# The upper half of the turned tokens shifted by a product, one copy, and another order of the bodies

**Profile.** How to read it: one execution, slowest core, us unless ns; L and a number is a source line. 1 busy time by engine, 2 the same in 40 slices (tenths; PEclk the granted TensorE clock), 3 DMA queues, 4 the chain that set the end, 5 groups by cost and what they waited for, 6 DMA issues and landing times.

```text
span 1904.3 us, 79576 instructions
## 1 busy us (share of the span) xinstructions
PE 1717.3 (90%) x29908; PEld 1238.0 (65%) x29908; DVE 1532.9 (81%) x3204; ACT 1538.2 (81%) x5065; POOL 1393.5 (73%) x1094
## 2 busy tenths in 40 slices
PE   4886799999999999999999999999999999999996
PEld 3554566666666666766666666666666666666675
DVE  3875778888888888888888888888888888888883
ACT  2553788888888888888888888888888888888883
POOL 1003877878878878788888788788787887887881
PEclk9796899999999999999999999999999999999998
DMA  5000111112111012111012110111210111210111
GB/s 165 12 1 3 33 36 28 29 30 70 44 33 33 22 33 66 44 33 33 22 33 66 47 39 24 33 44 44 55 33 22 33 46 43 55 33 22 41 29 35
DMA packets 53749, 73.59 MB, mean 39 GB/s; under 512 B 9504, under 2 KB 22970, under 8 KB 53568
## 3 DMA queue, kind: packets, MB, share of 16 engines
q1 hardware_dynamic: 52524, 71.66, 13.7%
q10 hardware_dynamic: 1172, 1.21, 0.2%
HBM read 21.46 MB, written 1.05 MB: 12 GB/s over the span
## 4 chain that ended last, share of the span: by engine, by line
PE 47%; ACT 29%; issue 17%; DVE 5%; POOL 1%; DVEq 1%; ACTq 0%; POOLq 0%
PE bank L1473 20%; ACT probs L744 15%; PE bank L1454 8%; PE bank L1556 5%; PE bank L1540 4%; PE bank L1513 4%; PE bank L1595 3%; DVE mx L1117 3%; ACT oT L762 3%; ACT L789 3%; PE bank L1582 3%; ACT sq L717 2%; ACT xp L723 2%; ACT qT L728 1%; DVE uT L1182 1%
## 5 line engine op out<-in xcount | busy, mean ns | idle before, releaser
L1473 PE MATMUL bank<-wqkv,xsT 128*128 128x512 f32 x1152 | 613.6, 622 | 76.2 <-DVE uT L1182 28.6
L744 ACT ACTIVATE probs<-bank,nb,rs 128x64 f32<-128x64 f32 x1536 | 611.8, 439 | 4.3 <-DVE nb L1125 2.5
L538 POOL TENSOR_TENSOR rs<-ss,neghalf 128x8 f32<-128x8 f32 x192 | 316.4, 1648 | 95.1 <-DVE ss L1111 84.8
L744 ACT ACTIVATION_READ_ACCUMULATOR probs<-bank,nb,rs 128x1 f32 x1536 | 368.0, 240 | 0.0
L526 POOL TENSOR_TENSOR qr<-rope_t,rope_u 128x512 f32<-128x512 f32 x192 | 249.9, 1301 | 140.7 <-ACT sq L717 140.7
L717 ACT ACTIVATE sq<-bank 128x512 f32<-128x512 f32 x384 | 233.8, 609 | 104.4 <-DVE rope_u L1099 102.2
L1097 DVE TENSOR_TENSOR rope_t<-bank,tabs 128x512 f32<-128x512 f32 x384 | 262.6, 684 | 68.5 <-PE bank L1473 68.3
L550 POOL TENSOR_TENSOR rs<-ss,neghalf 128x8 f32<-128x8 f32 x192 | 316.2, 1647 | 0.0
L1473 PEld LDWEIGHTS bank<-wqkv,xsT 128*128 128x128 f32 x1152 | 178.5, 191 | 187.8 <-issue 110.1
L1108 DVE TENSOR_REDUCE ss<-sq 128x16 f32<-128x1024 f32 x192 | 233.7, 1217 | 65.3 <-ACT sq L717 61.9
L533 POOL TENSOR_TENSOR k<-rope_t,rope_u 128x512 f32<-128x512 f32 x192 | 247.9, 1291 | 35.0 <-ACT sq L717 34.9
(11 more groups left out here) (153 smaller groups left out, 3194.9 us busy)
## 6 DMA issues: line engine op xcount, KB each, us to landing
xpT<-xp SPq DMA_DIRECT2D x384, 128.0 KB, 2.4
wqkv<-in_L_ffn_Wqkv SPq DMA_DIRECT2D x36, 256.0 KB, 3.0
wo<-in_L_ffn_Wo SPq DMA_DIRECT2D x24, 128.0 KB
ctx_g<-in_ctx SPq DMA_DIRECT2D x4, 512.0 KB, 5.4
w<-in_L_ffn_W SPq DMA_DIRECT2D x6, 341.0 KB, 2.9
mask_r<-in_mask_BxS_fk ACTq DMA_DIRECT2D x1, 1024.0 KB
out<-x SPq DMA_DIRECT2D x4, 256.0 KB, 3.3
w<-in_L_ffn_W SPq DMA_DIRECT2D x6, 128.0 KB
```

The lines of the kernel that those rows point to most:

```text
L538: pool.tensor_tensor(rs[:, par, g, 1, :], ss[:, g, 1, :], neghalf[:, :], ALU.pow).then_inc(k_norm, 1)
L744: ins = act.activation(probs[:, g, p, s, :], bank_s[s][:, c:c + SLOTS], ACT.Exp, bias=nb[:, g, p, s:s + 1], scale=rs[:, par, g, 0, h:h + 1 ...
L1473: pe.matmul(bank_a[b][:, :], xsT[:, d % 2, :], rhs, start=True, stop=True).then_inc(A_filled[b], 1)
```

**Timings so far.**

| | before |
|---|---|
| median of 3 runs | 1906.67 us (1903.31 to 1910.72) |
| profiled execution: its time, its span | 1906.06 us, 1904.3 us |
| PE busy, share of the span | 1717.3 us, 90% |
| weight loads (PEld) | 1238.0 us, 65% |
| DVE busy | 1532.9 us, 81% |
| ACT busy | 1538.2 us, 81% |
| POOL busy | 1393.5 us, 73% |

**Computes.**

```python
def shift_tokens(t):                 # the upper 64 columns come from the token before
    a, s = jnp.split(t, 2, -1)
    s = jnp.pad(s, ((0, 0), (1, 0), (0, 0)))[:, :-1]
    return jnp.concatenate([a, s], -1)

for i in range(6):                   # DIM 128, HEADS 16, DIM_HEAD 64, WINDOW 32
    x = attn_layer(shift_tokens(x), Wqkv[i], q_scale[i], k_scale[i], Wo[i]) + x
    x = ffn_layer(shift_tokens(x), ln_g[i], ln_b[i], W1[i], b1[i], W2[i], b2[i]) + x

def attn_layer(x, Wqkv, qs, ksc, Wo):
    q, k, v = jnp.split(x @ Wqkv, 3, -1)         # 1024 columns each, 16 heads
    q, k = rope(l2norm(q) * qs), rope(l2norm(k) * ksc)
    return local_attention(q, k, v) @ Wo         # softmax over this window of 32 and the one before

def ffn_layer(x, g, bln, W1, b1, W2, b2):
    a, gate = jnp.split(layernorm(x, g, bln) @ W1 + b1, 2, -1)      # 341 columns each
    return a * gelu(gate) @ W2 + b2
```

**Modification.** front_x, besides the transpose of xc, multiplies its upper 64 columns by the shift matrix, into partitions 64 to 127 of the same bank, over what the transpose put there. The first column comes out as zero from the matrix, so its memset is gone. copy_x then copies the bank in one activation.

The chunk m2 of the MLP and the MLP's output go to bank_o, which the attention's output has too, and no longer to bank_c; take_o makes PE wait for whoever reads bank_o last. bank_c keeps the projection and the shift of the MLP's tokens. The orders of the engines are changed, and the loop is cut at another point of the period (so the bodies run from -1 to 51, with the loop from 4 to 47). The core of the diff without the bodies:

```diff
@@ -251,11 +251,12 @@
         N_LDW = 16 * 12
         N_LDS = 16 * 4
 
-        T_ORDER = [("x", 1), ("q0", 0), ("p0", -1), ("k0", 0), ("q1", 0), ("n0", -4), ("n1", -4), ("p1", -1),
-                   ("k1", 0), ("x", 2), ("q0", 1), ("q1", 1), ("p0", 0), ("k0", 1), ("k1", 1), ("p1", 0)]
-
-        A_ORDER = [("v1", -1), ("q1", 0), ("k1", 0), ("o", -2), ("v0", 0), ("v1", 0), ("q0", 1), ("k0", 1),
-                   ("m0", -4), ("m1", -4), ("q1", 1), ("k1", 1), ("o", -1), ("v0", 1), ("q0", 2), ("k0", 2)]
+        T_ORDER = [("x", 0), ("q0", -1), ("p0", -2), ("k0", -1), ("q1", -1), ("k1", -1), ("p1", -2), ("q0", 0),
+                   ("x", 1), ("p0", -1), ("k0", 0), ("q1", 0), ("n0", -4), ("n1", -4), ("p1", -1), ("k1", 0)]
+        O_ORDER = [("out", -6), ("o", -3), ("o", -2), ("m2", -4)]
+
+        A_ORDER = [("m0", -6), ("m1", -6), ("q1", -1), ("k1", -1), ("o", -3), ("v0", -1), ("q0", 0), ("k0", 0),
+                   ("v1", -1), ("q1", 0), ("k1", 0), ("o", -2), ("v0", 0), ("v1", 0), ("q0", 1), ("k0", 1)]
 
         def on(q, d):
 
@@ -333,8 +334,8 @@
         XM_BODY = M_SETUP + len(X_PRO_M) + len(xm_turns(True, False)) - XM_STEP
         XT_END = XT_BODY + XT_STEP * (NG - 1) + len(xt_turns(False, True))
         XM_END = XM_BODY + XM_STEP * (NG - 1) + len(xm_turns(False, True))
-        Q_FIRST, Q_LAST = -1, 50
-        Q_LOOP = (3, 46)
+        Q_FIRST, Q_LAST = -1, 51
+        Q_LOOP = (4, 47)
         TR, AR = Ring(T_ORDER, XT_END), Ring(A_ORDER, 0)
 
         def due(engine, semaphore, n):
@@ -503,7 +504,6 @@
                 own(pool.memset(bq[32 * r:32 * r + 1, :], 1.0))
             pool.memset(neghalf[:, :], -0.5).then_inc(s_zero, 1)
             pool.wait_ge(s_zero, 1)
-            own(pool.memset(xsT[64:128, :, 0:1], 0.0))
             for m in (ident, ident_b, shift):
                 pool.memset(m[:, :], 0.0)
...
@@ -730,8 +730,7 @@
             def copy_x(q, d):
                 b = TR.bank("x", q, d)
                 act.wait_ge(T_filled[b], TR.after("x", q, d))
-                act.activation(xsT[0:64, d % 2, :], bank_t[b][0:64, 0:T], ACT.Copy)
-                act.activation(xsT[64:128, d % 2, 1:T], bank_t[b][64:128, 0:T - 1], ACT.Copy).then_inc(T_copied[b], 1)
+                act.activation(xsT[:, d % 2, :], bank_t[b][:, 0:T], ACT.Copy).then_inc(T_copied[b], 1)
 
             def softmax_exp(q, d, g, part):
                 t, par = 2 * q + d, d % 2
...
                     src = bank_a[b]
                 else:
                     act.wait_ge(mlp_c_filled, q + 1)
-                    src = bank_c
+                    src = bank_o
                 act.activation(uT[0:FS[c], c, :], src[0:FS[c], 2 * T:4 * T], ACT.Gelu,
                                bias=b1c[0:FS[c], 1, c, ds(layer, 1)]).then_inc(gelu_done, 1)
 
             def body(q):
...
@@ -1178,7 +1177,7 @@
                 layer = q // NP
                 dve.wait_ge(gelu_done, FC * q + MLP_ORDER.index(c) + 1)
                 b = AR.bank(f"m{c}", q, 0) if c < 2 else None
-                src = bank_a[b] if c < 2 else bank_c
+                src = bank_a[b] if c < 2 else bank_o
                 ins = dve.scalar_tensor_tensor(uT[0:FS[c], c, :], src[0:FS[c], 0:2 * T], b1c[0:FS[c], 0, c, ds(layer, 1)],
                                                uT[0:FS[c], c, :], ALU.add, ALU.mult)
                 if c < 2:
@@ -1189,7 +1188,7 @@
             def add_mlp(q):
                 dve.wait_ge(w2_done, q + 1)
                 dve.wait_ge(xmb_ready, q + 1)
-                dve.tensor_tensor(y[:, pair_of(q)], bank_c[:, 0:2 * D], xmb[:, :, :].rearrange("p b d -> p (b d)"),
+                dve.tensor_tensor(y[:, pair_of(q)], bank_o[:, 0:2 * D], xmb[:, :, :].rearrange("p b d -> p (b d)"),
                                   ALU.add).then_inc(y_new, 1)
                 if type(q) is int:
...
@@ -1460,7 +1459,10 @@
 
             def front_x(q, d):
                 pe.wait_ge(xc_ready, 2 * q + d + 1)
-                turns("x", q, d, [xc[:, :]])
+                b = TR.bank("x", q, d)
+                due(pe, T_copied[b], TR.before("x", q, d))
+                pe.transpose(bank_t[b][:, 0:T], xc[:, :], ident[:, :])
+                pe.matmul(bank_t[b][64:128, 0:T], xc[:, 64:128], shift[:, :], start=True, stop=True).then_inc(T_filled[b], 1)
 
             def products(q, d, name, rhs, chunks):
                 t = 2 * q + d
@@ -1518,12 +1520,33 @@
                 pe.wait_ge(P_normed, 2 * (2 * q + d) + g + 1)
                 turns(f"p{g}", q, d, [probs[:, g, p, :, :].rearrange("p s n -> p (s n)") for p in range(PG)])
 
+            def take_o(q, name, d):
+
+                i = next(i for i, (n, e) in enumerate(O_ORDER) if n == name and (e - d) % 2 == 0)
+                by, d0 = (d - O_ORDER[i][1]) // 2, 0
+                while True:
+                    i -= 1
+                    if i < 0:
+                        i, d0 = len(O_ORDER) - 1, d0 - 2
+                    n, e = O_ORDER[i]
+                    e += d0 + 2 * by
+                    if type(q) is not int or 0 <= 2 * q + e < TS:
+                        break
+                    if 2 * q + e < -4:
+                        return
+                if n == "o":
+                    pe.wait_ge(O_copied, 2 * q + e + 1)
+                elif n == "m2":
+                    pe.wait_ge(c_gated, q + e // 2 + 1)
+                else:
+                    pe.wait_ge(y_new, q + e // 2 + NP + 1)
+
             def attend(q, d):
 
 
                 par = d % 2
                 b = AR.bank("o", q, d)
-                due(pe, O_copied, 2 * q + d)
+                take_o(q, "o", d)
                 due(pe, A_read[b], 2 * AR.before("o", q, d))
                 for bt, n in TR.latest(["p0", "p1"], q, d):
                     pe.wait_ge(T_copied[bt], TR.after(n, q, d))
@@ -1547,7 +1570,8 @@
                 i, n = d % 2, INNER // P
                 if k == 0 and i == 0:
                     pe.wait_ge(w_ol, 64 * ((2 * q + d) // NB) + 64)
-                    pe.wait_ge(y_new, q + d // 2 + NP)
+                    pe.wait_ge(y_new, NP)
+                    due(pe, xn_ready, q + d // 2)
                 if k == 0:
                     pe.wait_ge(O_copied, 2 * q + d + 1)
                 if k == 2:
@@ -1577,7 +1601,8 @@
                     due(pe, A_read[b], 2 * AR.before(f"m{c}", q, 0))
                     dst, done = bank_a[b], A_filled[b]
                 else:
-                    dst, done = bank_c, mlp_c_filled
+                    take_o(q, "m2", 0)
+                    dst, done = bank_o, mlp_c_filled
                 for i in range(2):
                     ins = pe.matmul(dst[0:FS[c], 2 * T * i:2 * T * (i + 1)], w1[:, FI * i + P * c:FI * i + P * c + FS[c]],
                                     xnT2[:, :], start=True, stop=True)
@@ -1589,32 +1614,75 @@
                 pe.wait_ge(A_read[b0], 2 * AR.after("m0", q, 0))
                 pe.wait_ge(A_read[b1], 2 * AR.after("m1", q, 0))
                 pe.wait_ge(c_gated, q + 1)
+                take_o(q, "out", 0)
                 pe.wait_ge(w_2l, 32 * (q // NP) + 32)
                 for i in range(2):
                     for c in range(FC):
-                        ins = pe.matmul(bank_c[:, D * i:D * (i + 1)], uT[0:FS[c], c, T * i:T * (i + 1)], w2[0:FS[c], c, :],
+                        ins = pe.matmul(bank_o[:, D * i:D * (i + 1)], uT[0:FS[c], c, T * i:T * (i + 1)], w2[0:FS[c], c, :],
                                         start=(c == 0), stop=(c == FC - 1))
                 ins.then_inc(w2_done, 1)
 
             def body(q):
...
```

More of the change, by code:

```diff
@@ L561, in body @@
             def body(q):
+                if on(q, -1):
+                    add_k(q, -1, 0)
+                if on(q, -1):
+                    rsqrt_k(q, -1, 0)
+                if on(q, -1):
+                    scale_k(q, -1, 0)
+                if on(q, -1):
+                    rsqrt_q(q, -1, 0)
+                if on(q, -1):
+                    add_q(q, -1, 1)
+                if on(q, -1):
+                    add_k(q, -1, 1)
+                if on(q, -1):
+                    rsqrt_k(q, -1, 1)
+                if on(q, -1):
+                    scale_k(q, -1, 1)
+                if on(q, -1):
+                    rsqrt_q(q, -1, 1)
+                if on(q, 0):
+                    add_q(q, 0, 0)
                 if on(q, 0):
@@ L571, in body @@
                     add_q(q, 0, 1)
+                if on(q, 0):
+                    add_k(q, 0, 1)
                 if on(q, -4):
                     ln_rsqrt(q - 2)
-                if on(q, 0):
-                    add_k(q, 0, 1)
                 if on(q, 0):
@@ L585, in body @@
                     add_bias(q - 2)
[L586 to L605, removed]
             for q in range(Q_FIRST, Q_LOOP[0]):
@@ L793, in body @@
                 if on(q, -1):
+                    square(q, -1, 0, 1)
+                if on(q, -6):
+                    gelu(q - 3, 2)
+                if on(q, -6):
+                    gelu(q - 3, 0)
```

(180 more changed lines are left out.)

**Predicted.** No engine alone was taken to set the pace: PE waits for ACT and DVE a few times in each pair. Copy -13, product +5 and orders -17 summed to -25 us, 1882 us, range 1842 to 1920.

**Outcome.** Faster: a run takes 0.5% less time than it did.

| | before | after |
|---|---|---|
| median | 1906.67 us (7 runs, 1902.99 to 1910.72) | 1896.83 us (7 runs, 1893.37 to 1900.54) |
| ratio, 95% interval | | 0.995 (0.9936 to 0.9965) |
| profiled execution: its time, its span | 1906.06, 1904.3 us | 1900.54, 1898.7 us |
| pace: one pair in the steady part | 35.13 us | 34.77 us |
| the last four such intervals together | 117.5 us | 123.9 us |

The kernel is faster by 9.8 us, 0.5%, where 25 us had been forecast. The pace is the time between DVE's adds of the MLP's output (48 in a run), as the mean of the intervals from the third to the 43rd, which lie within 0.15 us of each other in either kernel. Over these 41 the 0.36 us make 14.8 us, another 2 come from the interval ahead of them, and the end gives 6.4 us back. The profiled execution of after was the slowest of its seven, and it reached its first q product 4.5 us later than that of before.

A forecast was written before the change was run, and what follows sets the result against it.

The forecast's parts named there:

- The copy's term: ACT's upper copy of xsT (L734) goes away, on the chain of waits once in a pair: 0.27 us, 13 us in all.
- The product's term: The shift product on PE costs what a same-size transpose does, 0.11 us, once in a pair on the path: 5 us back.
- The orders' term: PE's waits ahead of L1473's products, 1.1 us a pair: a third won net by new orders, 0.35 us a pair, 17 us.
- The rival: On shared bank_o attend waits for DVE's add, about 1 us lost a pair: 1931 us; slower by over 0.5% given 0.25.

**Why the forecast had the side right and the size wrong.**

**The main cause.** The change won 9.8 us and not 25, above all because the shift product costs PE 558 ns for each batch and not 110. With the product taken out the changed kernel takes 1870.6 us: 26 us are lost to it. With the product made 128 columns wide, and written beside the transpose instead of over it, it takes 1880.9 us: 16 of those 26 us come from its 64 columns between products that are 128 wide (or, as far as that run shows, from writing over the transpose), the other 10 from its two passes, the two matmul instructions of an f32 product.

**What bounds the pace: read rightly, but the terms were added as if each stood alone.** The prediction said that no engine sets the pace alone and that PE waits a few times in each pair. That holds, and it makes the parts depend on each other. With the old copies in two pieces, the product changes the pace of the new orders by 0.05 us a pair (35.05 and 35.11; 6 us by the medians, 1908.4 and 1914.4); with the single copy, by 0.60 (34.17 and 34.77; 26 us). PE's time counts most once ACT is relieved.

**The copy's term, -13 us: right in kind, too small.** The prediction took the duration of the copy that goes away, 0.27 us, once in a pair. On the new orders with the product, the copy in two pieces made the kernel about 18 us slower; on the old orders without a product the single copy made it 18 us faster. The trace shows why: with one copy the next activation starts 0.16 us behind the copy's start, with two pieces 0.57 to 0.61 us behind it, since the pieces don't overlap with their followers. Here an instruction's price is the distance between starts, not its duration. That the copy counts once in a pair was right: at the pair's other copy, between two gelus, the next gelu starts 0.60 us behind the copy's start with two pieces and with one alike, as long as there is no product.

**The product's term, +5 us: the step that failed.** The prediction priced the product as a transpose of the same size, 0.11 us (eight of them took 0.87 us in the chain of before). A transpose is one pass; an f32 product is two instructions, which the count of that row (x8 for eight transposes) and of the product rows (two for each) had shown. Then the product is 64 columns wide: the transpose ahead of it occupied PE for 203 ns in place of 109, its two passes 160 and 202 in place of some 110 each, and the next product but one started 0.1 us later still. By the Trainium skill, TensorEngine Tiling (Array Packing), Key Properties, changing the tiling mode drains TensorE. The trace agrees with it as far as it goes: 334 of the 558 ns went away when the product was made as wide as its neighbours, though that edit also moved what it writes. The trace of before speaks for the width at least behind the product: there the first pass of project behind the attention's 64 wide products, which write to other banks, takes 213 ns and the ones after it 112, and with the shift product ahead of it the same pass takes 213 ns as well. So this part of the price, 0.1 us, could be read before the change; how the other 0.23 us divide between the width and the writing over the transpose was not taken apart. Between the MLP's chunks the gelu started 1155 ns behind the copy's start in place of 598, so that product was paid in full there. Moved behind the MLP's chunks it cost as much (34.74 us a pair against 34.77), so it is PE's time and not the wait of one gelu that is paid.

**The orders' term, -17 us: not a number by itself.** With the old copies and no product the new orders took 1908.4 us, nothing won. With product and single copy the old orders took 1925.3 us and the new ones 1896.8, 28 us won. The reading behind the term was right only in part: the wait ahead of the q, k, v products fell from 19.4 to 2.8 us in 400 with the whole change. But the new orders alone brought it down to 8.9 us and won nothing, and the single copy alone, on the old orders, to 8.8 us with 18 us won: the length of that wait did not measure what was to be won. Read along one way through the measured kernels, the change is by the medians: single copy -17.9 us, product on top +36.6 us, new orders on top -28.5 us, together -9.8. So it was partly luck that the side was right: the product cost five to seven times its term (26 us on the new orders, 37 on the old), and the copy and the orders, both worth more than forecast, outweighed it.

**The rival.** The wait of the attention's output for DVE's add on the shared bank came, with 0.5 us in a pair (5.7 us in 400), and it stands in the chain of waits. It was not enough to turn the sign. The bank sharing was not tried by itself, so what it costs net stays open.

**The end.** The prediction said nothing of it. The last four intervals between the adds of the MLP take 123.9 us and not 117.5: 6.4 us given back. Part of this is read from the chain of waits of after: two of the final additions now stand on the path, ahead of the normalisation that PE waits for.

```profile
1805.23 0.42 DVE y L1191
1805.65 1.77 DVE x L1201 x2
...
1807.58 1.53 DVE probs L1138
```

In the chain of before no such addition stands at that place. With the orders alone the same four intervals take 121.7 us, and in each kernel with the new orders 121.6 us or more, against 117.5 to 120.1 us with the old ones. So the orders account for about 4 of the 6 us; the rest was not taken apart.

**What to carry to other kernels.**

Price a new instruction by a row of its own kind: the same number of passes, the same width as its neighbours, and from start to start with what stands around it. When work moves from one nearly full engine to another, ask what the receiving engine's time is worth after the move, not before it; two kernels with one part each tell less than the four combinations, and here the parts were worth +17.5 and 0 us alone and -10 together. A copy of 64 partitions was no cheaper on ACT than one of 128: from its start to the next start it took 0.27 us and the full one 0.16, and two of them with what follows took 0.57 to 0.61 us.

**What the runs showed of the hardware.**

- A 64 column wide f32 product of 128 columns between 128 wide ones takes PE 558 ns more from the transpose ahead of it to the second product behind it, the same product 128 wide (and beside the transpose, not over it) 224 ns more.
- In the kernel before, the first pass of a 128 wide product behind 64 wide ones takes 213 ns, the next one 112 ns.
- ACT starts the next activation, if that has nothing to wait for, 0.16 us behind the start of a copy of 128 x 128, while the copy itself lasts 0.35 us (or 0.27 us, with another activation behind it, in the kernel with the old orders and one copy). Behind a copy of 64 partitions it starts only when that one has ended. By the Trainium skill, ScalarE: Activation LUTs, What ACT_TABLE_LOAD costs, activations back to back overlap by about 93 ns. The trace agrees for the activation ahead of the copies (xp ended 0.10 us behind the start of the first piece), but not for the pieces of 64 partitions, which overlap by nothing, nor for the full copy, which overlaps with sq by 0.19 us.
